# The front block of a six-layer decoder kernel in another order, with matmuls on a zero tile at its start

**Profile.** One profiled execution on the slowest core, in us unless ns is written; L12 is line 12 of the kernel. 1 busy time (PEld: TensorE's weight loads), 2 busy tenths in 40 slices (PEclk: granted clock), 3 DMA queues, 4 the chain that ended last, 5 costly groups with the idle time before them and its releaser, 6 DMA issues.

```text
span 428.6 us, 8666 instructions; the slowest of 8 cores (424.0 to 428.6 us)
## 1 busy us (share of the span) xinstructions
PE 397.1 (93%) x2812; PEld 311.0 (73%) x2812; DVE 304.0 (71%) x898; ACT 289.4 (68%) x774; POOL 213.1 (50%) x206
## 2 busy tenths in 40 slices
PE   2875899999999999999999999999999999999966
PEld 2554677777778787777787877877877887877834
DVE  1555988778777778778688678689678689678411
ACT  2652386994966993867975867967849957739611
POOL 3274634868314966334966145875047694043000
PEclk9996899999999999999999999999999999999979
DMA  7988020403446303465203475103592014401000
GB/s 188 235 239 300 8 74 11 164 3 98 130 135 186 102 2 98 133 184 173 63 1 100 132 222 160 38 2 115 144 308 83 2 44 128 135 9 42 14 0 13
DMA packets 17908, 45.18 MB, mean 105 GB/s; under 512 B 3184, under 2 KB 5296, under 8 KB 17864
## 3 DMA queue, kind: packets, MB, share of 16 engines
q1 hardware_dynamic: 16776, 43.78, 33.9%
q10 hardware_dynamic: 1088, 0.85, 0.9%
HBM read 41.21 MB, written 0.26 MB: 97 GB/s over the span
## 4 chain that ended last, share of the span: by engine, by line
PE 74%; DVE 9%; ACT 5%; issue 3%; POOLq 0%; ACTq 0%; POOL 0%; DVEq 0%
PE ring L791 18%; PE ring L895 14%; PE acc L864 8%; PE acc L917 8%; PE ring L833 5%; PE ring L804 4%; PE mix L849 3%; PE score L822 2%; DVE with_cos L1100 2%; PE score L818 2%; PE ring L903 2%; PE ring L766 2%; PE mix L851 2%; DVE with_sin L1096 1%; ACT probs L965 1%
## 5 line engine op out<-in xcount | busy, mean ns | idle before, releaser
L305 POOL TENSOR_TENSOR weights_low<-raw_weights,weights_high 128x512 fp32r<-128x512 f32 x72 | 100.4, 1409 | 45.4 <-ACT weights_high L300 45.3
L965 ACT ACTIVATE probs<-probs,shift 128x128 f32<-128x128 f32 x192 | 75.3, 396 | 9.3 <-DVE shift L1119 8.6
L1119 DVE CUSTOM_DVE_ANT_0 probs<-score,const,query_scale 128x128 f32<-128x128 f32 x192 | 56.4, 346 | 18.5 <-PE score L823 12.4
L895 PE MATMUL ring<-weights_whole,xnT 128*128 128x342 f32 (+1 forms) x192 | 66.0, 468 | 1.9 <-ACT xnT L989 1.3
L1027 POOL TENSOR_SCALAR sums_sq<-sums_sq 128x8 f32<-128x8 f32 x48 | 15.5, 322 | 104.0 <-DVE sums_sq L1082 102.6
L791 PE MATMUL ring<-weights_high,xT_high 128*128 128x512 f32 x144 | 65.1, 452 | 1.2 <-DVE xT_low L1067 0.9
L791 PE MATMUL ring<-weights_high,xT_low 128*128 128x512 f32 x144 | 58.4, 405 | 0.0
L791 PE MATMUL ring<-weights_low,xT_high 128*128 128x512 f32 x144 | 58.0, 403 | 0.0
L947 ACT ACTIVATE with_sin<-ring 128x512 f32<-128x512 f32 x48 | 28.8, 600 | 34.7 <-PE ring L791 32.1
L895 PEld LDWEIGHTS ring<-weights_whole,xnT 128*128 128x128 f32 x192 | 35.3, 196 | 18.6 <-ACT xnT L989 4.5
L864 PE MATMUL acc<-weights_whole,oT 128*128 128x256 f32 x192 | 45.6, 386 | 0.2 <-ACT oT L981 0.2
(11 more groups left out here) (142 smaller groups left out, 798.9 us busy)
## 6 DMA issues: line engine op xcount, KB each, us to landing
raw_weights<-in_weights SPq DMA_DIRECT2D x36, 512.0 KB, 8.2
weights_whole<-in_weights SPq DMA_DIRECT2D x18, 512.0 KB, 4.7
weights_whole<-in_weights SPq DMA_DIRECT2D x12, 342.0 KB, 4.3
weights_whole<-in_weights SPq DMA_DIRECT2D x12, 340.0 KB, 4.5
v_mid<-v SPq DMA_DIRECT2D x24, 128.0 KB, 2.3
weights_whole<-in_weights SPq DMA_DIRECT2D x6, 256.0 KB, 6.5
const<-in_const SPq DMA_DIRECT2D x1, 512.0 KB, 15.4
scales<-in_qk_scales SPq DMA_DIRECT2D x1, 384.0 KB, 17.2
```

The costliest lines, as they stand in the source:

```text
L305: eng.tensor_tensor(low, raw, high.bitcast(FP32), ALU.subtract).then_inc(self.low_made, 1)
L895: pe.matmul(out, xnT[:, h, :], w[:, h, :], start=(h == 0), stop=False)
L965: last = act.activation(probs[:, G % 2, h, :], probs[:, G % 2, h, :], ACT.Exp, bias=shift[:, G % 2, h:h + 1], scale=-1.0, accum_out=sums[: ...
L1119: dve.tensor_tensor_reduce(out=probs[:, G % 2, h, :], in0=score[h % 2][:, k % 2 * 2 + h // 2, :], in1=const[:, MASK_AT + t * P:MASK_AT + ( ...
```

**Starting point.**

| | before |
|---|---|
| times of three runs, us | 428.38, 444.08, 444.82 (median 444.08) |
| profiled execution, us | 430.41 |
| span of its slowest core, us | 428.6 (cores: 424.0 to 428.6) |
| busy in the span, us: PE, DVE, ACT, POOL | 397.1, 304.0, 289.4, 213.1 |
| mean granted TensorE clock, slowest core | 0.98 |
| front block, slowest core | 0 to about 36.2 us |
| PE busy in 0 to 35 us | 19.06 us |
| DMA busy share in 5 to 35 us | 0.79 to 1.02 |

**Task.**

```python
# x, ctx: (256, 256) per core; W1: (64, 256), W2: (256, 64)
x = x + gelu((ln(x) @ W_K.T) @ W1.T) @ W2.T            # memory read
q = ln(x) @ Wq + bq;  k = ctx @ Wk + bk;  v = ctx @ Wv + bv
x = x + softmax(q @ k.T / 16) @ v                      # cross attention
y = ln(x)
for i in range(6):                                     # the layers
    y = attn_layer(shift(y), Wqkv[i], qs[i], ks[i], Wo[i]) + y
    y = ffn_layer(shift(y), g[i], bln[i], W1[i], b1[i], W2[i], b2[i]) + y
x = x + y
```

**Patch.** The order of the lists in `front` changes, and `FRONT_PIECES` goes from 9 to 8, so that piece 8 is split in `layers`.

- Loads: Wv, Wq and bv are issued ahead of the first weight chunk, and the three bias loads behind it.
- PE: 9 matmuls on a zeroed 128x128 tile ahead of the first real one, 3 more behind the hidden matmul, all into a bank that scores overwrite later. Both halves of the keys and the values come behind the memory read; the bias of the scores comes behind the turns.
- ACT: three pieces instead of four ahead of the copy of the folded Wq and keys; the rounding of the bias rows goes from ahead of the Gelu to behind the second turn, then two pieces, the exponentials, and three pieces.
- POOL: clears the zero tile first; it splits no piece until the second norm has been applied, then all eight, and then the root of the third norm.
- DVE: the addition of the read, the second norm and the addition to v come ahead of the bias rows.

```diff
--- before.py
+++ after.py
@@ -59,3 +59,3 @@
 
-FRONT_PIECES = 9
+FRONT_PIECES = 8
 
@@ -84,3 +84,3 @@
 ACT_START = [
-    ("input", 0), ("split", 0, 9), ("split", 0, 10), ("unit", 0, 0, Q), ("unit", 0, 0, K), ("unit", 0, 1, Q), ("turn", 0, 0, Q),
+    ("input", 0), ("split", 0, 8), ("split", 0, 9), ("split", 0, 10), ("unit", 0, 0, Q), ("unit", 0, 0, K), ("unit", 0, 1, Q), ("turn", 0, 0, Q),
     ("unit", 0, 1, K), ("turn", 0, 0, K), ("split", 0, 11), ("exp", 0, 0, 0), ("unit", 0, 0, V), ("exp", 0, 0, 1), ("input", 1),
@@ -343,2 +343,3 @@
         sel_raw = sb("sel_raw", [BIAS_ROWS, DEPTH * P])
+        idle = sb("idle", [P, P])
 
@@ -362,3 +363,3 @@
         half_set, bias_high_made, bias_odd_made, rows_made = sem("half_set"), sem("bias_high_made"), sem("bias_odd_made"), sem("rows_made")
-        rows_cleared = sem("rows_cleared")
+        rows_cleared, idle_cleared = sem("rows_cleared"), sem("idle_cleared")
         block = ctx.enter_context(nc.Block())
@@ -376,2 +377,6 @@
             sp.dma_start(bqk[:], D["cross_bqk"]).then_inc(bqk_in, 16)
+            sp.dma_start(wv[:], halves("cross_wv")).then_inc(wv_in, 16)
+            sp.dma_start(wqt[:], halves("cross_wqt")).then_inc(wq_in, 16)
+            sp.dma_start(bv[:], D["cross_bv"].broadcast_to([P, DIM])).then_inc(bv_in, 16)
+            W.load(sp, 0, 0)
             sp.dma_start(bias_raw[:], D["bias_rows"]).then_inc(bias_in, 16)
@@ -379,6 +384,2 @@
             sp.dma_start(sel_raw[:], D["bias_select"]).then_inc(bias_in, 16)
-            W.load(sp, 0, 0)
-            sp.dma_start(wqt[:], halves("cross_wqt")).then_inc(wq_in, 16)
-            sp.dma_start(wv[:], halves("cross_wv")).then_inc(wv_in, 16)
-            sp.dma_start(bv[:], D["cross_bv"].broadcast_to([P, DIM])).then_inc(bv_in, 16)
             for at in range(1, 4):
@@ -412,2 +413,9 @@
 
+            def keep_busy(n):
+
+                for _ in range(n):
+                    pe.matmul(score_b[:, 1, 0:P], idle[:], idle[:], start=True, stop=True)
+
+            pe.wait_ge(idle_cleared, 1)
+            keep_busy(9)
             pe.wait_ge(fold_in, 32)
@@ -421,4 +429,2 @@
                 turn(0, t)
-            pe.wait_ge(ctx_in, 32)
-            keys(0)
 
@@ -429,3 +435,3 @@
             last.then_inc(hid_ready, 1)
-            keys(1)
+            keep_busy(3)
 
@@ -436,2 +442,11 @@
 
+            pe.wait_ge(ctx_in, 32)
+            for m in range(HALVES):
+                keys(m)
+            pe.wait_ge(wv_in, 16)
+            for t in range(TILES):
+                for h in range(HALVES):
+                    last = pe.matmul(v_b[:, t, :], ctxT[:, h, t * P:(t + 1) * P], wv[:, h, :], start=(h == 0), stop=(h == HALVES - 1))
+            last.then_inc(v_ready, 1)
+
             pe.wait_ge(wq_in, 16)
@@ -448,8 +463,7 @@
 
-            pe.wait_ge(bq_spread, 1)
-            score_bias(0)
             for t in range(TILES):
                 turn(1, t)
-
-            score_bias(1)
+            pe.wait_ge(bq_spread, 1)
+            for t in range(TILES):
+                score_bias(t)
             pe.wait_ge(wqk_out, 1)
@@ -461,7 +475,2 @@
 
-            pe.wait_ge(wv_in, 16)
-            for t in range(TILES):
-                for h in range(HALVES):
-                    last = pe.matmul(v_b[:, t, :], ctxT[:, h, t * P:(t + 1) * P], wv[:, h, :], start=(h == 0), stop=(h == HALVES - 1))
-            last.then_inc(v_ready, 1)
             for t in range(TILES):
@@ -493,4 +502,2 @@
                 turn(0, t)
-            act.wait_ge(bias_in, 48)
-            act.copy(bias_high[:], bias_raw[:]).then_inc(bias_high_made, 1)
             act.wait_ge(hid_ready, 1)
@@ -502,3 +509,3 @@
             last.then_inc(k_out, 1)
-            for piece in range(4):
+            for piece in range(0, 3):
                 W.split_high(act, piece)
@@ -508,3 +515,5 @@
                 turn(1, t)
-            for piece in range(4, 7):
+            act.wait_ge(bias_in, 48)
+            act.copy(bias_high[:], bias_raw[:]).then_inc(bias_high_made, 1)
+            for piece in range(3, 5):
                 W.split_high(act, piece)
@@ -517,3 +526,3 @@
                 act.copy(probsT[:, :, t * P:(t + 1) * P], probs_b[t][:, :, 0:P]).then_inc(probs_out, 1)
-            for piece in range(7, FRONT_PIECES):
+            for piece in range(5, FRONT_PIECES):
                 W.split_high(act, piece)
@@ -522,2 +531,3 @@
         def _(pool):
+            pool.memset(idle[:], 0.0).then_inc(idle_cleared, 1)
             pool.memset(T["half"][:], -0.5).then_inc(half_set, 1)
@@ -535,5 +545,5 @@
             root(0)
-            W.split_low(pool, 0)
             root(1)
-            for piece in range(1, FRONT_PIECES):
+            pool.wait_ge(normed, 2 * TILES)
+            for piece in range(FRONT_PIECES):
                 W.split_low(pool, piece)
@@ -568,10 +578,2 @@
 
-            dve.wait_ge(bias_in, 48)
-            dve.wait_ge(rows_cleared, 1)
-            dve.tensor_copy(T["select"][0:BIAS_ROWS, :], sel_raw[:])
-            dve.tensor_scalar(bias_odd[:], bias_raw[:], bias_signs[:, 0:1], None, ALU.mult).then_inc(bias_odd_made, 1)
-            dve.wait_ge(bias_odd_made, 1)
-            dve.wait_ge(bias_high_made, 1)
-            dve.scalar_tensor_tensor(T["bias"][0:BIAS_ROWS, :], bias_high[:].bitcast(FP32), bias_signs[:, 1:2], bias_odd[:], ALU.mult, ALU.add).then_inc(rows_made, 1)
-
             for t in range(TILES):
@@ -584,2 +586,12 @@
             apply(1, x, lambda t: xn[:, t, :])
+            dve.wait_ge(v_ready, 1)
+            dve.wait_ge(bv_in, 16)
+            dve.tensor_tensor(v[:], v_b[:], bv[:].unsqueeze(1).broadcast_to([P, TILES, DIM]), ALU.add).then_inc(v_out, 1)
+            dve.wait_ge(bias_in, 48)
+            dve.wait_ge(rows_cleared, 1)
+            dve.tensor_copy(T["select"][0:BIAS_ROWS, :], sel_raw[:])
+            dve.tensor_scalar(bias_odd[:], bias_raw[:], bias_signs[:, 0:1], None, ALU.mult).then_inc(bias_odd_made, 1)
+            dve.wait_ge(bias_odd_made, 1)
+            dve.wait_ge(bias_high_made, 1)
+            dve.scalar_tensor_tensor(T["bias"][0:BIAS_ROWS, :], bias_high[:].bitcast(FP32), bias_signs[:, 1:2], bias_odd[:], ALU.mult, ALU.add).then_inc(rows_made, 1)
 
@@ -590,5 +602,2 @@
                 dve.tensor_scalar(shift[:, t:t + 1], top[:, t:t + 1], -(DIM ** -0.5), None, ALU.mult).then_inc(shifted, 1)
-            dve.wait_ge(v_ready, 1)
-            dve.wait_ge(bv_in, 16)
-            dve.tensor_tensor(v[:], v_b[:], bv[:].unsqueeze(1).broadcast_to([P, TILES, DIM]), ALU.add).then_inc(v_out, 1)
             dve.wait_ge(exp_done, TILES)
```

More of the change, by code:

```diff
@@ L567, in _ @@
             dve.tensor_copy(bq_wide[:], bqk[:, 0:HALVES].unsqueeze(2).broadcast_to([P, HALVES, P])).then_inc(bq_spread, 1)
+            for t in range(TILES):
+                dve.wait_ge(read_ready, t + 1)
+                dve.tensor_tensor(x[:, t, :], read_b[t][:, 0, :], x[:, t, :], ALU.add).then_inc(read_added, 1)
+            for t in range(TILES):
+                dve.wait_ge(read_added, t + 1)
+                state(x, t)
+            aggregate(1)
+            apply(1, x, lambda t: xn[:, t, :])
+            dve.wait_ge(v_ready, 1)
+            dve.wait_ge(bv_in, 16)
+            dve.tensor_tensor(v[:], v_b[:], bv[:].unsqueeze(1).broadcast_to([P, TILES, DIM]), ALU.add).then_inc(v_out, 1)
             dve.wait_ge(bias_in, 48)
@@ L577, in _ @@
             for t in range(TILES):
[L578 to L586, removed]
                 dve.wait_ge(score_ready, t + 1)
```

**Predicted.** The front block's end was taken as bound by a chain through all engines, loads and list order, with the layers' work unchanged. Ending that block 2.0 us earlier gave 428.4 - 2.0 = 426.4 us, range 422.5 to 443.

**Outcome.** Slower: a run takes 0.56% more time than it did.

The changed kernel is slower by about half a per cent: ratio to the kernel before 1.0056, 95% interval 1.0035 to 1.0076, from 429.73 to 432.05 us. The medians over all 42 executions of each are 445.97 before and 432.35 after; most of those before were disturbed on one die, which the ratio leaves out, so the two medians can't be set against each other. The profiled execution took 432.21 us (430.41 before); its longest core span is 429.6 us, core 4 (428.6 before, core 2).

The account below looks back on a forecast made before the run.

Parts of the forecast that it names:

- within 2%: Whole kernel: time within 2% of the kernel before, chance 0.91; faster by over 2% had 0.05, slower 0.04.
- The memory read no longer stands behind the wait for Wk: Front block: the wait for Wk, which ended at 12.47 us, no longer precedes the read; second norm ends some 7 us earlier.
- The second norm is applied with GpSimd idle, saving 1.9 us: Front block, second norm: its two operations take 0.74 us instead of 2.62 us with GpSimd idle, saving 1.9 us.
- ScalarE's table load at 24.2 instead of 26.09 us, the last statistics at 29.8 instead of 32.42 us: Front block: despite ScalarE's rounding of bias rows and two pieces first, load at 24.2 us and last statistics about 29.8 us.
- The root of the third norm would wait for the low splits, which would end at 31.9 us: Front block's end: root stands behind eight low splits, 1.26 us each; they end at 31.9 us instead of 33.87.
- The gap ahead of the layers and its clock of 0.50 stay: TensorE ahead of the layers: idle gap stays, and with it the clock of 0.50 in the layers' first matmuls.
- The rival that it named: Layers: about 431 us if first half-clock phase grew by a unit and piece 8 held GpSimd and VectorE; no separate chance.
- The matmuls on zeros cost nothing and may spare something: TensorE, front block: zero matmuls run in idle time and may spare the keys, 2.07 us a half, part of their duration.

**Why the prediction was wrong.**

The prediction was 426.4 us, 2.0 us faster; the kernel became slower, 1.0056 (1.0035 to 1.0076), or 429.73 to 432.05 us. The range 422.5 to 443 us held the time and "within 2%" was right, but the direction was not. Two steps failed. The front block was to end 2.0 us earlier and ended 0.07 us earlier, and the layers behind it were put at no change and took 1.21 us longer. The sum also started from 428.4 us, the lowest time of the kernel before, 1.3 us below the 429.73 us from which the ratio counts.

**Main cause.** TensorE runs at half clock (granted 0.50 of 2.4 GHz, so 1.2 GHz) for another stretch in layer 0, in 46 to 54 us, on all eight cores instead of two. It follows some 3 us in which TensorE is busy for half of the time (1.41 of 3.00 us on core 6). Before the change the cores without that stretch took 390.1 us for the layers and the two with it 392.1 us; after it all take 391.5 to 392.4 us. With three matmuls that compute nothing in each of two idle gaps of layer 0 the stretch was gone on all eight cores, the layers took 390.39 instead of 391.82 us, and the ratio fell to 0.9992 (0.9972 to 1.0012). The slowdown was there because the front block, which should have paid for more than this, paid for nothing: its end moved from 35.60 to 35.53 us.

Step by step:

- *The memory read no longer stands behind the wait for Wk.* Right in kind: the second statistics begin 2.9 us earlier (7 us were forecast for the end of the norm; 5.0 were measured).
- *The second norm is applied with GpSimd idle, saving 1.9 us.* Right: 2.62 us became 0.74 us on every core. The Trainium skill, "SBUF — State Buffer", section "Who interferes with whom", says that VectorE in its two-port mode and GpSimd take their shared ports by an exclusive lock. The trace agrees: the norm is fast with GpSimd idle, and VectorE's product of the bias rows takes 2.06 us in the changed kernel on core 4, where GpSimd splits beside it, against 1.04 us on core 2 before, where GpSimd stood idle.
- *ScalarE's table load at 24.2 instead of 26.09 us, the last statistics at 29.8 instead of 32.42 us.* Here the sum failed: in the mean of eight cores the load moved from 24.96 to 24.84 us, and the third statistics from 31.24 to 32.01 us. Four terms were missing or mis-sized.
  - What stands ahead of the scores. The 5.0 us won by the norm are 1.0 us at ScalarE's copies of the second turn (23.39 to 22.37 us) and 1.2 us at the first scores. On most cores TensorE is busy throughout: keys, values, fold, turns and bias of the scores stand one after the other behind the read. The keys took 3.78 us on core 4 and 1.99 us on core 3; on core 0, with 3.50 us, the granted clock was 0.50 in most of that time. On cores 3 and 6, where the keys were quick, TensorE stood idle for 1.74 and 1.97 us ahead of the scores instead, behind ScalarE, whose first weight piece had waited 3.23 and 3.38 us for its load; the change issues that load behind Wv, Wq and bv.
  - ScalarE's list. From those copies to the table load it takes 2.47 us instead of 1.57, as ScalarE now rounds the bias rows there. The prediction had counted this rounding; to reach 24.2 us the copies would have had to end at 21.7 us (24.2 - 2.47, an estimate). With the bias rows cut to 16 of 1620 columns on ScalarE and VectorE, it took 1.95 us from scores to exponential instead of 3.69.
  - VectorE's list, which was left out. Its sum of the bias rows (1.89 us on core 4) stands ahead of the maximum and waits for ScalarE's rounding. It holds the exponentials for 0.41 us in the mean beyond the end of ScalarE's table load.
  - The clock. With the values multiplied early, TensorE had nothing to do ahead of the turned probabilities (1.9 us idle on core 4), and the second cross product ran partly at half clock, 1.63 us instead of 1.03. With eight zero matmuls in that gap it was 1.03 us on all cores, and from the turn to the statistics it took 3.41 instead of 4.86 us.
- *The root of the third norm would wait for the low splits, which would end at 31.9 us.* They ended at 32.97 us in the mean, but in the changed kernel the root did not wait: the statistics came so late that the splits were done (1.14 us from statistics to norm on VectorE of core 4, the time of the root itself). The mechanism is real, though, and appeared as soon as the chain was quicker: with the front gap filled VectorE waited 2.28 us there, with the bias rows cut 2.39 us. It is the next limit behind the others.
- *The gap ahead of the layers and its clock of 0.50 stay.* True, and not all: the prediction looked at the first phase at half clock and took the rest of the layers as fixed. The rival that it named, about 431 us by a longer first phase at half clock and by piece 8, was right only in that the clock costs the time. The first phase was not longer (it ended 6.4 us behind the layers' first matmul before and 5.9 us after, in the mean); a new one came some 7 us behind its end. And piece 8 is not the reason: with nine pieces split in the front block the layers of cores 4 to 7 still took 392.0 us, all four with the stretch.
- *The matmuls on zeros cost nothing and may spare something.* Without them the ratio was 1.0055: no difference that can be measured. The keys took 2.0 us on four of eight cores with them and on one of eight without.

**What stays open.** Why the change puts all eight cores into the stretch of layer 0, where two had it before. TensorE's work there is the same: before, it was busy for 1.49 of 3.00 us on core 6 and the clock stayed at 1.00, and for 1.50 of 3.00 us on core 2 and the clock fell to 0.50. What goes with the stretch is where the first phase at half clock ends. In the traces of the kernel before, the changed one and the five edits that leave layer 0's gaps open (56 cores), that end lay 5.32 to 6.91 us behind the layers' first matmul on 35 cores, and all 35 have the stretch; it lay at 4.54 to 5.03 or 6.94 to 7.96 us on the other 21, and none has it. In the changed kernel it lay at 5.57 to 6.73 us on all eight. With the gaps of layer 0 filled it lay in that range on seven of eight cores, and none had the stretch. The Trainium skill, "TensorE: Matmul & The Clock Gate", section "What's actually happening", says that the monitor which sets the clock runs freely and doesn't start with the kernel, so that the point of a change of clock depends on where the work falls in it. The trace agrees, in that equal idle times lead to a fall on one core and not on another. Which part of the new order brings that end into this range on all eight cores, no run shows: the stretch was on 4 cores with the values put back behind the scores, on 7 without the zero matmuls, on 6 with nine pieces, on 6 with the front gap filled and on 2 with the bias rows cut.

**What to carry to other kernels.**

When an order of work is changed, add up the whole path of every engine that feeds the chain's next step, from the moment at which its inputs are there: here TensorE's products and, on ScalarE, a wait for weights and the rounding of the bias rows, with a 1.9 us sum on VectorE behind it, took back what an earlier norm had won. Work that is off the critical path may still be what holds TensorE's clock: the values' product delayed the turned probabilities by some 0.7 us where it stood (exponential to turn 1.35 us before, 0.62 after), and moving it away opened a gap after which the cross product took 1.6 times as long. Where the trace shows a stretch at 0.50 behind a thinly used one, a few matmuls without use in the gaps are a cheap test of what the clock costs, and here also the cure.

**What the runs showed of the hardware.**

The clock fell without any long idle time: on core 6 after, TensorE was busy for 1.41 of 3.00 us, with no gap longer than 0.8 us, and the next 3 us were granted 0.50. With the gaps filled it was busy for at least 2.5 us of any 3.00 us in the same place, and the clock stayed at 1.00 on all eight cores. Cores with the stretch nearly always have the longer phase at half clock near 410 us too (26 of 27), so the two have to be told apart. Of the 52 cores without stretches at 0.81 between 130 and 328 us, the 26 with the stretch and the longer late phase took 392.0 us for the layers in the mean, the 10 with the late phase alone 390.6 us, and the 15 with neither 390.0 us: the stretch costs some 1.4 us, and between 1.0 us (391.8 in the changed kernel, 390.9 with its gaps filled) and 2.0 us (392.4 and 390.4 in the kernel before) in single kernels. The operation on 12 rows of 1620 columns costs VectorE 1.89 us (core 4 after) and on 16 columns still 0.66 us (core 4, bias rows cut).
